# Two of the eight heads of each gathered row are scaled on ScalarE in a graph network's three edge layers

## What was changed

VectorE's `message` handles heads 0 to 5 of both gathered rows of a chunk. Heads 6 and 7 are scaled on ScalarE, one instruction of 128 x 32 for each head and row, so four for each chunk, at the end of ScalarE's step. The sum waits for both engines. Nothing else differs.

```diff
+DH = 6
...
         def gather(n):
             pe.wait_ge(s_msg, n + 1)
+            pe.wait_ge(s_msg_a, W * (8 - DH) * (n + 1))
...
         def message(n):
             dve.wait_ge(s_a, fores(n // SB - 1) + (n % SB) // 4 + 1)
-            v = G[:, n % RING, :, D:ROW].rearrange("p w (h d) -> p w h d", h=8)
-            dve.tensor_tensor(v, v, G[:, n % RING, :, ROW:CELL].unsqueeze(3).to_broadcast([128, W, 8, 32]), ALU.mult).then_inc(s_msg, 1)
+            v = G[:, n % RING, :, D:D + 32 * DH].rearrange("p w (h d) -> p w h d", h=DH)
+            dve.tensor_tensor(v, v, G[:, n % RING, :, ROW:ROW + DH].unsqueeze(3).to_broadcast([128, W, DH, 32]), ALU.mult).then_inc(s_msg, 1)
...
+        def last_heads(n):
+            act.wait_ge(s_a, fores(n // SB - 1) + (n % SB) // 4 + 1)
+            for i in range(W):
+                for h in range(DH, 8):
+                    v = G[:, n % RING, i, D + 32 * h:D + 32 * h + 32]
+                    act.activation(v, v, ACT.Identity, scale=G[:, n % RING, i, ROW + h:ROW + h + 1]).then_inc(s_msg_a, 1)
...
             if part(n, 3):
                 fade_out(part(n, 3))
+            if 0 <= n - LAG < NCH:
+                last_heads(n - LAG)
```

More of the change, by code:

```diff
@@ L798, in edge_phase @@
     (s_abs, s_e, s_etm, s_et, s_kx, s_prod, s_sc, s_mask, s_max, s_stm, s_fore, s_top, s_fpre, s_fade, s_back, s_sub, s_a,
-     s_frm, s_fr, s_fsm, s_resc, s_keep, s_msg, s_out, s_agg, s_zero) = (c.sem(f"{x}{tag}") for x in (
+     s_frm, s_fr, s_fsm, s_resc, s_keep, s_msg, s_msg_a, s_out, s_agg, s_zero) = (c.sem(f"{x}{tag}") for x in (
          "x_abs", "x_e", "x_etm", "x_et", "x_kx", "x_prod", "x_sc", "x_mask", "x_max", "x_stm", "x_fore", "x_top", "x_fpre",
-         "x_fade", "x_back", "x_sub", "x_a", "x_frm", "x_fr", "x_fsm", "x_resc", "x_keep", "x_msg", "x_out", "x_agg", "x_zero"))
+         "x_fade", "x_back", "x_sub", "x_a", "x_frm", "x_fr", "x_fsm", "x_resc", "x_keep", "x_msg", "x_msga", "x_out", "x_agg", "x_zero"))
     landed = [c.sem(f"x_in{r}{tag}") for r in range(RING)]
```

## The computation

```python
def _ga_layer(h, src, dst, Wq, Wk, Wv, Wo, g, b):
    q = (h @ Wq).reshape(n, H, DK)
    k = (h @ Wk).reshape(n, H, DK)
    v = (h @ Wv).reshape(n, H, DV)
    e = jnp.sum(q[dst] * k[src], axis=-1) / np.sqrt(DK).astype(np.float32)
    m = jax.ops.segment_max(e, dst, num_segments=n)
    a = jnp.exp(e - m[dst])
    z = jax.ops.segment_sum(a, dst, num_segments=n)
    alpha = a / (z[dst] + 1e-09)
    msg = v[src] * alpha[:, :, None]
    agg = jax.ops.segment_sum(msg, dst, num_segments=n).reshape(n, H * DV)
    ...
```

## The kernel as it stood

| | before |
|---|---|
| median of 3 runs | 5652.79 us (5641.72 to 5653.64) |
| profiled execution | 5649.73 us, span 5648.0 us |
| TensorE busy | 4130.3 us (73%) |
| VectorE busy | 3803.1 us (67%) |
| ScalarE busy | 1355.9 us (24%) |
| GpSimd busy | 1907.5 us (34%) |
| mean granted TensorE clock | 0.749 of full speed |

### One profiled run, no edit

How to read it: one execution, slowest core, us unless ns; L and a number is a source line. 1 busy time by engine, 2 the same in 40 slices (tenths; PEclk the granted TensorE clock), 3 DMA queues, 4 the chain that set the end, 5 groups by cost and what they waited for, 6 DMA issues and landing times. The chain is left out here.

```text
span 5648.0 us, 67535 instructions
## 1 busy us (share of the span) xinstructions
PE 4130.3 (73%) x16628; PEld 2886.6 (51%) x16628; DVE 3803.1 (67%) x7840; ACT 1355.9 (24%) x5370; POOL 1907.5 (34%) x1964
## 2 busy tenths in 40 slices
PE   3676466578777768678778776877777785777798
PEld 3443343345555446545555553555554564666576
DVE  8899889578888854558888865888887322333222
ACT  0333033122222212122222211222221222322222
POOL 0000000055665500135565621655653005774000
PEclk9766566777777778787777777777777885555899
DMA  0211021255555600045555543555555002001000
GB/s 22 68 60 36 22 68 38 66 158 156 158 156 154 147 12 0 11 149 156 154 158 156 155 90 115 159 154 156 159 157 120 9 0 42 10 10 6 1 0 23
DMA packets 184277, 490.36 MB, mean 87 GB/s; under 512 B 48449, under 2 KB 69324, under 8 KB 183439
## 3 DMA queue, kind: packets, MB, share of 16 engines
q0 software_dynamic: 128512, 387.54, 25.7%
q1 hardware_dynamic: 55427, 98.88, 5.9%
HBM read 456.46 MB, written 29.80 MB: 86 GB/s over the span
## 5 line engine op out<-in xcount | busy, mean ns | idle before, releaser
L834 POOL DMA_INDIRECT G_x<-table,idx x1464 | 1492.3, 1019 | 1799.8 <-POOLq L88 844.8
L859 PE MATMUL bank<-G_x,E_x 128*125 128x264 f32 x2928 | 1039.0, 490 | 181.4 <-DVE agg L989 174.6
L859 PEld LDWEIGHTS bank<-G_x,E_x 128*125 128x125 f32 x2928 | 690.9, 243 | 423.6 <-issue 267.5
L851 PE MATMUL bank<-ktab,ET_x 125*128 x1464 | 608.1, 506 | 69.0 <-ACT ET_x L1047 37.6
L914 DVE TENSOR_TENSOR prod_x<-G_x,bank 128x512 f32<-128x512 f32 x732 | 497.1, 679 | 215.6 <-DMA G_x<-table,idx 187.8
L979 DVE TENSOR_TENSOR G_x<-G_x 128x512 f32<-128x512 f32 x732 | 497.8, 680 | 0.0
L921 DVE TENSOR_REDUCE score_x<-prod_x 128x16 f32<-128x512 f32 x732 | 493.4, 674 | 1.0
L1758 POOL DMA_INDIRECT G_r<-rtable,idx_f x356 | 362.6, 1019 | 259.4 <-POOLq L88 151.2
L1047 ACT COPY ET_x<-bank 125x128 f32<-125x128 f32 x732 | 191.8, 262 | 968.9 <-PE bank L844 958.1
L851 PEld LDWEIGHTS bank<-ktab,ET_x 125*128 125x128 f32 x1464 | 297.6, 252 | 145.4 <-issue 127.8
L989 DVE TENSOR_TENSOR agg<-agg,bank 125x264 f32 x732 | 302.9, 414 | 98.6 <-issue 76.1
(11 more groups left out here) (527 smaller groups left out, 7066.4 us busy)
## 6 DMA issues: line engine op xcount, KB each, us to landing
G_x<-table,idx POOLq DMA_INDIRECT x1464, 3.7
table<-out_t SPq DMA_DIRECT2D x75, 224.0 KB
b_r_e<-edge_rows_e SPq DMA_DIRECT2D x21, 610.4 KB
b_code_e<-edge_rows_e SPq DMA_DIRECT2D x42, 273.4 KB
b_r_f<-edge_rows_f SPq DMA_DIRECT2D x14, 610.4 KB
b_code_f<-edge_rows_f SPq DMA_DIRECT2D x28, 273.4 KB
G_r<-rtable,idx_f POOLq DMA_INDIRECT x356, 2.4
park<-H SPq DMA_DIRECT2D x2, 2800.0 KB
```

Source lines behind the costliest of these rows:

```text
L834: pool.indirect_dma_start(G[:, n % RING, i, 0:ROW], None, table, bass.IndirectOffsetOnAxis(ap=idx[:, W * n + i:W * n + i + 1], axis=0)).th ...
L851: pe.matmul(kx[n % 2][:, 0:D], ET[:, n % 2, :], ktab[:, bass.ds(at, 1), :].rearrange("p o n -> p (o n)"), start=True, stop=True).then_inc( ...
L859: mm = pe.matmul(out_bank[n % 2][0:P, 0:ZC], E[:, n % ERING, :], G[:, n % RING, i, D:CELL], start=(i == 0), stop=(i == W - 1))
```

## A guess before measuring

VectorE was taken as the limit in about three of a group's eight steps, gathers or TensorE in the others. Net 1.2 - 0.4 = 0.8 us for some 91 groups, about 73 us, less a third: 5700 us, between 5610 and 5770.

## Timing with the edit

Run time went up by 2.3%.

The changed kernel took 5778.62 us (5770.03 to 5798.93, 8 runs) against 5647.33 us (5641.72 to 5653.64, 8 runs) for the kernel before, run beside it: 131 us more, a ratio of 1.0234 with a 95% interval of 1.0219 to 1.0248. The forecast was 5700 us within 5610 to 5770: slower was right, the size was not.

The account below looks back on a forecast made before the run.

Parts of the forecast that it names:

- the sum starts late, by 1.2 us: On TensorE, in the shift's step: the sum waits for ScalarE's four instructions, about 0.8 us, and begins 1.2 us later.
- the late sum costs a group these 1.2 us and no more: TensorE has no pause between sum and product, so the late sum costs each of some 91 groups 1.2 us.
- a third of the loss could be taken off, since TensorE's clock catches up: A third comes off the net loss of about 73 us, as TensorE's clock is at its higher level in some groups.
- VectorE's saving counts in three of eight steps, 0.4 us per group: VectorE's multiply saves 0.13 us per chunk, counting only between late gather and shift, where VectorE is the limit: 0.4 us per group.
- later sums make the gathers late as well: Later sums free ring slots later, so GpSimd's next gathers are late too; no separate size given.
- The way to the other side, 5575 us: TensorE's stretch absorbs the late sum; nearly all 0.13 us per chunk count: about 5575 us. Faster by over 0.2%: chance 0.22.

## Looking back

### Why the prediction had the direction right and the size wrong

**The main cause.** The change lost 131 us (5647.33 to 5778.62 us, ratio 1.0234) because ScalarE's four instructions for a chunk stand at the end of its step. In one step of eight they stand there behind ScalarE's wait for the shift, VectorE's subtraction of the maxima from the scores. One step later they stand behind its wait for the fade row, a small result of TensorE by which earlier sums are rescaled. They need neither. The sum of the chunk then starts 0.10 us after the fourth of them, and TensorE runs late, and with it VectorE's next products. With the four ahead of the first wait the kernel took 5655.1 us against 5646.6 us for the kernel before; ahead of both it took 5640.1 us against 5648.9 us, 0.14% faster. Work, engine and amounts were the same in all three. The same amount of work on constants, with VectorE doing all eight heads, took 5825.6 us when the sum waited for it and 5649.4 us when it did not. The Trainium skill has the rule under which this happens, PSUM — Partial Sum Buffer, section "Engine vs sequencer instructions": the queues of ScalarE, VectorE and GpSimd are strictly first in, first out. By that rule, the trace agrees: ScalarE idles 6.87 us ahead of the exponentials, and the four start behind them, at 1632.40.

**That the sum starts late, by 1.2 us: right in kind, too small.** The forecast let the four take 0.8 us and start as soon as the exponentials and the fade had started. They took 0.94 us, with starts (0.94 - 0.31) / 3 = 0.21 us apart and 0.31 us for the last. Averaged over 81 groups the sum started 1.36 us later relative to the shift (0.38 to 1.74 us). The Trainium skill's page ScalarE: Activation LUTs, section "Rules for kernel authors", budgets about 0.3 us for an instruction whose bias is given per partition and 0.83 ns per element, which for 32 elements is an estimate of 0.33 us. These have a scale per partition, and the trace has 309 ns for one.

**That the late sum costs a group these 1.2 us and no more: wrong, and the step that failed.** In the kernel with the same ScalarE work waited for and all eight heads on VectorE, the late sums cost 179 us (5825.6 against 5646.6 us), 1.96 us for each of the 91.5 groups of eight chunks. TensorE runs the sum, the fade row, the next transposes and the spread in order, and the delay grew on it: the product two steps past the sum came 1.51 us later, the one after that 1.85 us. The first 0.15 us of growth is the sum itself, which took 2.09 us from its start to its end where it took 1.94 us. The other 0.34 us is the second wait, for the fade row, which the forecast did not have. With the four ahead of the first wait alone, the first of these products came 4.76 us after the shift (4.75 us in the kernel before), but the second 9.28 us (8.95 us before). With them ahead of the second wait too, the time fell by another 15 us, from 5655.1 to 5640.1 us.

**That a third of the loss could be taken off, since TensorE's clock catches up: wrong.** Next to nothing was caught up. In the kernel with the work waited for and all eight heads on VectorE, the product that a late sum delays most came 1.88 us late (10.83 against 8.95 us after the shift), and the whole group, from product to product, still took 1.77 us more (29.11 against 27.34 us). The granted clock in the first layer's stretch went from 0.76 to 0.75, in the whole run from 0.749 to 0.741.

**That VectorE's saving counts in three of eight steps, 0.4 us per group: near in size, by luck.** The size per message was right, 680 to 547 ns, 0.13 us. Beside the late sum the saving was worth 47 us, 0.51 us per group: 5825.6 us with eight heads on VectorE, 5778.6 us with six. But the forecast's reason was that VectorE is the limit in three steps of the kernel before, and that isn't so: with six heads on VectorE and no work at all for the other two, where no sum is late, the kernel took 5637.6 us against 5646.6 us, 9 us, or 0.1 us per group. VectorE's idle time ahead of the product and the collect took back 77 of the 97 us. So a group lost 1.96 - 0.51 = 1.45 us, 133 us over the three layers (131 us measured), where the forecast had (1.2 - 0.4) less a third, 49 us. Why the saving is worth so little alone stays open: VectorE's wait for gathered rows grew from 187.8 to 217.1 us, but no run isolated it.

**That later sums make the gathers late as well: not seen as a cost.** GpSimd did wait longer for sums to free ring slots, 739.8 us instead of 626.8 us, but the product's wait for gathered rows was 187.8 us before and 184.5 us after. The delay reached VectorE through TensorE's order: the product's wait for the spread rose from 0.6 to 104.3 us, that of the collect for the sum from 21.8 to 120.2 us.

**The way to the other side, 5575 us,** on which TensorE absorbs the late sum and nearly all 0.13 us of each message count, was not open with this edit at all: without any price for ScalarE's share the time was 5637.6 us.

### What to carry to other kernels

Before work is given to an engine with room, look at what it waits for, not at how busy it is: an idle engine in the middle of a wait can't take work that stands behind that wait. Place the new instructions ahead of every wait that they don't need; here that turned 131 us lost into 9 us won (ratio 0.9986, 0.9976 to 0.9996). And price the saving by itself, with the moved work left out: here that run gained 0.14%, and the best placement tried, with the moved work done, gained the same.

### What was not expected of the hardware

2928 extra ScalarE instructions, 689 us of busy time, cost the kernel 2.8 us (5649.4 against 5646.6 us, ratio 1.0006, 0.9996 to 1.0015) as long as nothing waited for them: neither VectorE, whose product stayed at 679 ns, nor TensorE, whose matmuls of the sum took 489 against 490 ns, became slower. Small ScalarE instructions overlapped: 309 ns each, but started 0.21 us apart.

When an instruction waits for two engines, the profile can name the wrong one. It puts 73.3 us of TensorE's waits at the sum down to VectorE's message and 27.0 us to ScalarE, while in each of 81 groups the late sum starts 0.10 us after ScalarE's fourth instruction. In the group looked at, the message that it names, of 1632.49, is the next chunk's and had ended 0.4 us before the sum began.
